# Local attention layer of a decoder: values through DRAM as overlapping key stretches, inverse roots through logarithm and exponential

## The chip, the cores and the metric

One Trainium2 chip, all 8 cores. Cores 0 to 3 work on the first sequence of the batch, 4 to 7 on the second. The metric is the device time of the slowest core, in microseconds; less is better. TensorE is called PE here, VectorE DVE, ScalarE ACT, GpSimd POOL, SyncE SP.

## What is computed

The program is a decoder of four layers on x of shape (2, 512, 128). The change is in one part of the second layer, a stack of six blocks, each of local attention and a gated feed-forward. The reference, cut to that part:

```python
def attn_layer(x, Wqkv, qs, ksc, Wo):           # 16 heads of 64, window w = 32
    q, k, v = heads of x @ Wqkv                 # INNER = 1024 each
    q = l2norm(q) * qs; k = l2norm(k) * ksc     # t / max(norm(t), 1e-12)
    q, k = rotary with xpos scales (q), inverse scales (k)
    # each window of 32 queries sees its own 32 keys and the 32 before them
    sim = einsum('bhwie,bhwje->bhwij', bq, bk2) * 8.0
    sim = where(mask, -big, sim)
    out = einsum('bhwij,bhwje->bhwie', softmax(sim), bv2)
    return out.reshape(b, n, INNER) @ Wo
def ffn_layer(x, g, bln, W1, b1, W2, b2):
    xn = (x - mean) / sqrt(var + 1e-5) * g + bln
    a, gate = split(xn @ W1 + b1)
    return a * gelu(gate) @ W2 + b2
# per block, both on tokens of which half the features are shifted by one
x = x + attn_layer(shift_tokens(x), ...); x = x + ffn_layer(shift_tokens(x), ...)
```

## The kernel before

Every core computes all 512 tokens of its sequence in this part, `l1_ffn`. The work is cut in steps: a step is one tile of 128 tokens in one of the six blocks, 24 in all (`STEPS`), `tile(u) = u % 4`, `depth(u) = u // 4`. Each engine has one list of instructions, written out by a loop over s of 27 passes. In pass s four steps are in flight: step a = s is projected, rotated and scaled; step b = s - 1 has its heads transposed (`turn_heads`) and its scores made; step c = s - 2 has its probabilities transposed (`turn_probs`), applied (`apply`) and projected out (`project_out`); step e = s - 3 goes through the feed-forward. Within a pass the order on each engine is the order of the calls in that loop. It can't be changed at run time: an instruction that waits holds all behind it. Semaphores, one for each kind of result, carry the dependences; `x.then_inc(name, 1)` counts up and `wait_ge(name, n)` waits.

What touches the change:

- Queries and keys. `project(a, kind)` makes 1024 columns of queries (kind 0) or keys (kind 1) in PSUM banks 0 and 1. ACT squares them (`make_square`, L2035), DVE multiplies them with the rotary table (`take_rotations`, L2156 to L2158) into `rows` and `sined`, sums the squares (`sum_squares`, L2163). POOL adds the two parts (`add`, L2260) and multiplies with the inverse lengths (`scale`, L2255). The inverse lengths come from a square root on ACT (`root_lengths`, L2029), a floor and a reciprocal on DVE (`invert_lengths`, L2132, L2134).
- Values. They are never made. In the first two tiles of a block `value_products` multiplies each head's value weights with its output weights (16 products of 128x128, L1863), and the results are kept in `Wvo`. `turn_windows` (L1871) transposes the tokens of each window's 64 keys, ACT copies them (`copy_windows`), and `apply` (L1939) multiplies the probabilities with them in two halves of two windows. The outcome `y` has 16 heads of 128 features. `project_out` (L1949) is then 16 products of 128x128 weights with 128 columns. The second half of `apply` follows the scores, since it uses the same banks, 6 and 7, after ACT has copied the first (`copy_y`, L2079).
- Scores. `scores` opens with two products that write the band mask (L1905) and then makes 64 small ones (L1911, 64x32 weights, 64 columns). It waits for `gated`, which DVE's `gate(e)` (L2181) counts up: banks 2 and 3 are shared with the feed-forward. DVE then takes the maximum (L2187), subtracts it (L2191), ACT takes the exponential, DVE sums (L2138) and scales (`scale_probs`, L2142 and L2144).
- Layer norm of the feed-forward. Centring and variance on PE (L1955, L1960), root on ACT (`root_std`, L2054), reciprocal on DVE (`invert_std`, L2171), spreading over the partitions on PE (L1964), `gain_norm` on DVE (L2175), `shift_norm` on ACT, `widen` (L1975) and `narrow` (L1985) on PE.
- Tables. `core.bring_table` (L210) is a tiny ACT instruction that makes the load of a function's table fall at a chosen place. A pass has four loads: Gelu after `root_std`, Sqrt ahead of `copy_windows`, Exp ahead of `take_exp`, Sqrt behind it.
- Weights of the next block are fetched by SP while the present one runs; SP has nothing else to do in this part.

A matrix product in fp32 is recorded as two matmuls and two weight loads.

## Time and profile before

| | us |
|---|---|
| median of 3 runs | 1542.7 (1537.04 to 1566.61) |
| the profiled execution | 1526.16 |
| its span on the slowest core (core 3) | 1524.4 |
| spans of the eight cores | 1500.2 to 1524.4 |
| busy in the span: PE / DVE / ACT / POOL | 1185.5 / 857.1 / 797.4 / 277.8 |
| DMA, mean of the span | 40 GB/s |

Busy time is the time in which an engine had at least one instruction running. The profile is of one execution; the median is of others, 1.1% above it. The span is the first to the last instruction on core 3. The granted clock is the share of TensorE's full 2.4 GHz that the chip allowed.

### The profile page before, as it was taken

The page shows a single profiled execution, that of the slowest core. Times are in us where ns is not written, and L with a number is a line of the kernel's source. Part 1 is how long each engine was busy: PE and PEld are TensorE (multiplying, and loading weights), DVE is VectorE, ACT ScalarE, POOL GpSimd, SP SyncE. Part 2 cuts the span into 40 slices and gives each one's busy share as a digit, 9 for nine tenths or more (in the row PEclk, how much of TensorE's full clock was granted, in tenths as well). Part 3 has the DMA queues.
Part 4 walks back from the last instruction along what each step waited for, and adds up shares of the span by engine and source line. Part 5 has one row for each costly group of instructions (what it writes and reads, how often), then busy time and mean ns, then how long its engine had stood idle before and what let it go on. Part 6 is the DMA issues. An engine that isn't in the chain of part 4 may idle for free. (4 is left out here: it accounts for less than half of the span.)

```text
span 1524.4 us, 27005 instructions; the slowest of 8 cores (1500.2 to 1524.4 us)
## 1 busy us (share of the span) xinstructions
PE 1185.5 (78%) x9908; PEld 846.7 (56%) x9908; DVE 857.1 (56%) x1956; ACT 797.4 (52%) x1559; POOL 277.8 (18%) x195
## 2 busy tenths in 40 slices
PE   4796789974979678898898889988443888859864
PEld 2685565643546356666566666767321445626753
DVE  4432335644845378777777877783233984335342
ACT  3211332224857357777777777776322876515332
POOL 1220000000000253543445354430000000001010
PEclk8785679986989699999999999999655998869885
DMA  2000028001000011010101100000159303100000
GB/s 57 11 1 1 1 65 249 1 22 62 1 1 1 32 43 33 29 47 30 46 2 44 33 29 16 2 2 2 33 166 243 111 2 96 75 1 1 1 1 3
DMA packets 42132, 60.75 MB, mean 40 GB/s; under 512 B 7207, under 2 KB 33569, under 8 KB 40689
## 3 DMA queue, kind: packets, MB, share of 16 engines
q1 hardware_dynamic: 40769, 58.51, 13.1%
q8 instruction: 81, 1.33, 0.4%
q10 hardware_dynamic: 1232, 0.50, 0.2%
q14 instruction: 50, 0.41, 0.1%
HBM read 47.93 MB, written 11.08 MB: 39 GB/s over the span
## 5 line engine op out<-in xcount | busy, mean ns | idle before, releaser
L2260 POOL TENSOR_TENSOR rows<-rows,sined 128x1024 f32<-128x1024 f32 x48 | 113.0, 2354 | 217.5 <-DVE sined L2158 217.5
L210 ACT ACT_TABLE_LOAD x104 | 133.4, 1283 | 32.4 <-PEq L145 30.7
L1525 PE MATMUL ps<-work,prob 128*128 128x128 f32 (+1 forms) x768 | 124.3, 289 | 18.2 <-ACT prob L1563 10.3
L1525 PEld LDWEIGHTS ps<-work,prob 128*128 128x128 f32 (+1 forms) x768 | 98.2, 151 | 59.8 <-ACT prob L1563 35.8
L1851 PE MATMUL ps<-Wqk,shifted 128*128 128x512 f32 x192 | 99.2, 642 | 17.1 <-DVE sined L2158 13.9
L1589 DVE TENSOR_REDUCE top<-ps 128x1 f32<-128x512 f32 (+1 forms) x128 | 72.7, 580 | 62.3 <-PE ps L1516 62.1
L2255 POOL TENSOR_TENSOR rows<-rows,lengths 128x1024 f32<-128x1024 f32 x48 | 91.1, 1901 | 60.2 <-DVE lengths L2134 58.5
L1563 ACT ACTIVATE prob<-ps,top 128x154 f32<-128x154 f32 (+1 forms) x192 | 83.7, 495 | 21.3 <-DVE top L1589 20.8
L1949 PE MATMUL ps<-y,Wvo 128*128 128x128 f32 x768 | 91.4, 277 | 0.7 <-ACT y L2079 0.7
L1436 POOL MEMSET values<- 77x1024 f32 (+1 forms) x3 | 3.7, 1233 | 483.3 <-PEq L145 483.3
L1949 PEld LDWEIGHTS ps<-y,Wvo 128*128 128x128 f32 x768 | 87.6, 192 | 2.7 <-ACT y L2079 1.1
L1516 PE MATMUL ps<-keys,queries 72*128 72x512 bf16 x128 | 53.6, 429 | 44.5 <-DMA keys<-keys_parts 26.1
L1490 ACT COPY turned<-ps 128x512 f32<-128x512 f32 (+1 forms) x128 | 73.8, 578 | 22.8 <-PE ps L1525 22.4
L2079 ACT COPY y<-ps 128x512 f32<-128x512 f32 x96 | 51.6, 589 | 58.4 <-PE ps L1939 58.4
L2035 ACT ACTIVATE square<-ps 128x1024 f32<-128x1024 f32 x48 | 49.2, 1025 | 53.5 <-PE ps L1851 53.5
L2144 DVE TENSOR_TENSOR prob<-prob,sums 128x1024 f32<-128x1024 f32 x24 | 75.3, 3139 | 0.8
L2156 DVE TENSOR_TENSOR rows<-ps,table 128x1024 f32<-128x1024 f32 x48 | 58.5, 1220 | 27.1 <-ACT square L2035 27.1
L1894 PE MATMUL ps<-work,rows 128*128 128x128 f32 x384 | 55.7, 279 | 7.1 <-POOL rows L2255 5.8
L1280 ACT ACTIVATE gated<-ps 128x512 f32<-128x512 f32 x36 | 21.5, 597 | 74.0 <-PE ps L1237 74.0
L1851 PEld LDWEIGHTS ps<-Wqk,shifted 128*128 128x128 f32 x192 | 34.2, 198 | 46.7 <-issue 28.3
L1894 PEld LDWEIGHTS ps<-work,rows 128*128 128x128 f32 x384 | 44.2, 142 | 26.4 <-POOL rows L2255 10.1
L2163 DVE TENSOR_REDUCE lengths<-square 128x16 f32<-128x1024 f32 x48 | 57.9, 1206 | 0.0
(544 smaller groups left out, 2665.5 us busy)
## 6 DMA issues: line engine op xcount, KB each, us to landing
relative<-rows SPq DMA_DIRECT2D x32, 288.0 KB, 5.2
window<-relative SPq DMA_DIRECT2D x16, 512.0 KB, 6.9
Wqk<-in_L_ffn_Wqk SPq DMA_DIRECT2D x6, 1024.0 KB, 5.6
WvT<-in_L_ffn_WvT SPq DMA_DIRECT2D x6, 512.0 KB, 3.7
Wo<-in_L_ffn_Wo SPq DMA_DIRECT2D x6, 512.0 KB, 4.7
gate<-in_L_ffn_gate SPq DMA_DIRECT2D x9, 256.0 KB, 8.2
up<-in_L_ffn_up SPq DMA_DIRECT2D x9, 256.0 KB, 8.3
down<-in_L_ffn_down SPq DMA_DIRECT2D x9, 256.0 KB, 9.1
```

The source lines that it names most:

```text
L210: self.nc.scalar.activation(self.spare[:, self.tables - 1:self.tables], self.const["cols"][:, 0:1], func)
L1490: copy(turned[:, quad % 2, h % QUAD:h % QUAD + G, :, P * t:P * t + P], turned_at(i)).then_inc(done, 1)
L1525: mm = nc.tensor.transpose(turned_at(i)[:, g, k, :], prob[:, i % PR, g, a:a + m], core.const["ident"])
L1563: ins = nc.scalar.activation(prob[:, i % PR, g, :], src[:, g, :], ACT.Exp, bias=top[:, i % PR, g:g + 1])
L1589: nc.vector.reduce_max(best, score(i), AX, negate=True).then_inc(max_found, 1)
L1851: mm = nc.tensor.matmul(core.bank(half), xs[:, depth(s) % 2, WIN + P * tile(s):WIN + P * tile(s) + P], Wqk[:, depth(s) % 2, first:first + ...
L1894: mm = nc.tensor.transpose(core.bank(bank)[:, P * c:P * c + P], rows[:, (2 * u + side) % 4, P * (4 * part + c):P * (4 * part + c) + P], co ...
L1949: mm = nc.tensor.matmul(small(0), Wvo[:, depth(u) % 2, g, :], y[:, g, :], start=(g == 0), stop=(g == H16 - 1))
L2144: nc.vector.tensor_tensor(by_head(prob), by_head(prob), per_head(sums), ALU.mult).then_inc(probs_scaled, 1)
L2156: nc.vector.tensor_tensor(out, a, tab(0, 0, D64), ALU.mult)
L2255: nc.gpsimd.tensor_tensor(a, a, per_head(lengths[:, u % 2, kind, :]), ALU.mult).then_inc(scaled, 1)
L2260: nc.gpsimd.tensor_tensor(a, a, sined[:, kind, :], ALU.add).then_inc(added, 1)
```

## The change

All of it is in `l1_ffn`, its weights and their layout.

1. The values are made: `project_values` multiplies the tokens with the value weights in banks 0 and 1, behind `apply` and ahead of `scores`. ACT copies them to SBUF (`copy_values`), SP stores them in a scratch tensor in DRAM, waits for the store, and reads them back as four overlapping stretches of 64 keys for each tile, their first 512 columns to partitions 0 to 63 and the others to 64 to 127 (`of_windows`). The next `project(a, 0)` waits for `values_copied` instead of the rotations. `value_products`, `turn_windows` and their copies go.
2. `apply` is one piece of 64 small products (64x64 weights, 32 columns), ahead of the scores, and waits for `windows_loaded`. `y` has 8 chunks of 128, and `project_out` 8 products.
3. The inverse lengths are exp(-0.5 ln(max(sum, 1e-24))), the floor on DVE ahead of `gate`, the functions on ACT. The inverse deviation is likewise exp(-0.5 ln(var + eps)), all on ACT. DVE's reciprocals for both go. Of the four calls of `bring_table` two are left: Gelu, and Exp ahead of the lengths.
4. SP's list holds the weights of the next block (tokens' weights in tile 0, the others in tile 3) between the stores and loads of the values.

```diff
@@ -1821,21 +1821,39 @@
         small = lambda i: core.bank(5)[:, P * i:P * i + P]
         per_head = lambda a: a.unsqueeze(2).broadcast_to([P, H16, D64])
 
+        def of_windows(u, odd):
+
+            return (by_window[D64 * odd:D64 * odd + D64, u % 2],
+                    bass.AP(scratch, P * tile(u) * INNER + BLK * odd, [[INNER, LOOK], [WIN * INNER, PER_TILE], [1, BLK]]))
+
         @block.sync
         def _(sp):
-            for d in range(1, DEPTH):
-                if d >= 2:
-                    sp.wait_ge(made, 2 * TILES * (d - 1))
-                    sp.wait_ge(table_made, 2 * d)
-                for dst, src in for_tokens(d):
-                    sp.dma_start(dst, src).then_inc(tokens_loaded, 16)
-                sp.wait_ge(product_made, 2 * d)
-                for dst, src in for_values(d):
-                    sp.dma_start(dst, src).then_inc(values_loaded, 16)
-                if d >= 2:
-                    sp.wait_ge(x_added, TILES * (d - 1))
-                for dst, src in for_ffn(d):
-                    sp.dma_start(dst, src).then_inc(ffn_loaded, 16)
+            sp.dma_start(scratch.ap()[0:WIN, :].rearrange("t c -> (t c)").rearrange("(p a b) -> p a b", p=P, a=WC), k[:, :, 0:WIN]).then_inc(edge_stored, 16)
+            sp.wait_ge(edge_stored, 16)
+            for s in range(STEPS):
+                d = depth(s) + 1
+                if tile(s) == 0 and d < DEPTH:
+                    if d >= 2:
+                        sp.wait_ge(values_made, TILES * (d - 1))
+                        sp.wait_ge(table_made, 2 * d)
+                    for dst, src in for_tokens(d):
+                        sp.dma_start(dst, src).then_inc(tokens_loaded, 16)
+                if tile(s) == TILES - 1 and d < DEPTH:
+                    if d >= 2:
+                        sp.wait_ge(x_added, TILES * (d - 1))
+                    for dst, src in for_ffn(d):
+                        sp.dma_start(dst, src).then_inc(ffn_loaded, 16)
+                sp.wait_ge(values_copied, s + 1)
+                if s >= 2:
+                    sp.wait_ge(windows_loaded, 32 * (s - 1))
+                sp.dma_start(scratch.ap()[WIN + P * tile(s):WIN + P * tile(s) + P, :], values[:, s % 2]).then_inc(values_stored, 16)
+                sp.wait_ge(values_stored, 16 * (s + 1))
+                if s >= 2:
+                    sp.wait_ge(y_done, s - 1)
+                for odd in range(2):
+                    dst, src = of_windows(s, odd)
+                    sp.dma_start(dst, src).then_inc(windows_loaded, 16)
+            sp.wait_ge(windows_loaded, 32 * STEPS)
 
         @block.tensor
         def _(pe):
...
                     pe.wait_ge(x_shifted, 2 * (s - TILES + 1))
-                if s or kind:
-                    pe.wait_ge(rotated, 2 * s + kind)
+                if kind:
+                    pe.wait_ge(rotated, 2 * s + 1)
+                elif s:
+                    pe.wait_ge(values_copied, s)
                 for half in range(2):
                     first = INNER * kind + BLK * half
                     mm = nc.tensor.matmul(core.bank(half), xs[:, depth(s) % 2, WIN + P * tile(s):WIN + P * tile(s) + P],
-                                          Wqk[:, depth(s) % 2, first:first + BLK], start=True, stop=True)
+                                          Wqkv[:, depth(s) % 2, first:first + BLK], start=True, stop=True)
                 mm.then_inc(made, 1)
 
-            def value_products(d, r):
-                if d and r == 0:
-                    pe.wait_ge(values_loaded, 32 * d)
-                if d or r:
-                    pe.wait_ge(heads_copied, 4 * (TILES * d + r - SCORES) + 3)
-                for i in range(4):
-                    for odd in range(2):
-                        half = slice(D64 * odd, D64 * odd + D64)
-                        mm = nc.tensor.matmul(core.bank(6 + odd)[:, P * i:P * i + P], WvT[half, 4 * r + i, :], Wo[half, 4 * r + i, :], start=True, stop=True)
-                mm.then_inc(product_made, 1)
-
-            def turn_windows(u):
-                pe.wait_ge(heads_copied, 4 * u + 4)
-                for j in range(PER_TILE):
-                    b = PER_TILE * tile(u) + j
-                    for odd in range(2):
-                        mm = nc.tensor.matmul(core.bank(4)[LOOK * odd:LOOK * odd + LOOK, P * j:P * j + P], xs[:, depth(u) % 2, WIN * b:WIN * b + LOOK],
-                                              core.const["ident"], start=True, stop=True)
-                mm.then_inc(windows_turned, 1)
+            def project_values(s):
+                pe.wait_ge(rotated, 2 * s + 2)
+                for odd in range(2):
+                    first = 2 * INNER + BLK * odd
+                    mm = nc.tensor.matmul(core.bank(odd), xs[:, depth(s) % 2, WIN + P * tile(s):WIN + P * tile(s) + P],
+                                          Wqkv[:, depth(s) % 2, first:first + BLK], start=True, stop=True)
+                mm.then_inc(values_made, 1)
 
             def turn_heads(u, i):
...
@@ -1915,38 +1920,35 @@
             def turn_probs(u, i):
                 if i == 0:
                     pe.wait_ge(probs_scaled, u + 1)
-                weights_made = live(u + VALUES) and tile(u + VALUES) < 2
-                if weights_made:
-                    pe.wait_ge(product_copied_v if i else product_copied_a, 2 * depth(u + VALUES) + tile(u + VALUES) + 1)
-                elif live(u + 1):
+                if live(u + 1):
                     pe.wait_ge(heads_copied, 4 * (u + 1) + 2 + i)
                 elif live(u - 1):
-                    pe.wait_ge(y_copied_b if i else y_copied_a, 2 * u)
+                    pe.wait_ge(y_copied, 2 * (u - 1) + 1 + i)
                 for c in range(4):
                     mm = nc.tensor.transpose(core.bank(6 + i)[:, P * c:P * c + P], prob[:, P * (4 * i + c):P * (4 * i + c) + P], core.const["ident"])
                 mm.then_inc(probs_turned, 1)
 
-            def apply(u, r):
-                if r == 0:
-                    pe.wait_ge(probs_copied, 2 * u + 2)
-                    pe.wait_ge(windows_copied, u + 1)
-                else:
-                    pe.wait_ge(y_copied_a, 2 * u + 1)
-                    pe.wait_ge(y_copied_b, 2 * u + 1)
-                for j in range(2 * r, 2 * r + 2):
-                    for odd in range(2):
-                        half = slice(D64 * odd, D64 * odd + D64)
-                        mm = nc.tensor.matmul(core.bank(6 + odd)[:, BLK // 2 * (j % 2):BLK // 2 * (j % 2) + BLK // 2].rearrange("p (m q) -> p m q", m=WC),
-                                              xwin[half, u % 2, j, :], turned[half, :, WIN * j:WIN * j + WIN], start=True, stop=True)
+            def apply(u):
+                pe.wait_ge(probs_copied, 2 * u + 2)
+                pe.wait_ge(windows_loaded, 32 * (u + 1))
+                for i in range(4):
+                    for j in range(PER_TILE):
+                        for low in range(2):
+                            for odd in range(2):
+                                half, m = slice(D64 * odd, D64 * odd + D64), 4 * low + i
+                                mm = nc.tensor.matmul(core.bank(6 + odd)[D64 * low:D64 * low + D64, P * i + WIN * j:P * i + WIN * j + WIN],
+                                                      by_window[half, u % 2, j, D64 * m:D64 * m + D64], turned[half, m, WIN * j:WIN * j + WIN], start=True, stop=True)
                 mm.then_inc(y_done, 1)
 
             def project_out(u):
+                if depth(u) and tile(u) == 0:
+                    pe.wait_ge(ffn_loaded, 64 * depth(u))
                 if live(u - 1):
                     pe.wait_ge(gained, u)
                 for odd in range(2):
-                    pe.wait_ge(y_copied_b if odd else y_copied_a, 2 * u + 2)
-                    for g in range(odd, H16, 2):
-                        mm = nc.tensor.matmul(small(0), Wvo[:, depth(u) % 2, g, :], y[:, g, :], start=(g == 0), stop=(g == H16 - 1))
+                    pe.wait_ge(y_copied, 2 * u + 1 + odd)
+                    for i in range(4 * odd, 4 * odd + 4):
+                        mm = nc.tensor.matmul(small(0), Wo[:, depth(u) % 2, i, :], y[:, i, :], start=(i == 0), stop=(i == WC - 1))
                 mm.then_inc(projected, 1)
...
@@ -2011,12 +2009,11 @@
                 if live(e):
                     widen(e)
                 if live(c):
-                    apply(c, 0)
+                    apply(c)
+                if live(a):
+                    project_values(a)
                 if live(b):
-                    turn_windows(b)
                     scores(b)
-                if live(c):
-                    apply(c, 1)
                 if live(e):
                     narrow(e)
                 if live(c):
@@ -2024,9 +2021,11 @@
 
         @block.scalar
         def _(act):
-            def root_lengths(u):
-                act.wait_ge(summed, 2 * u + 2)
-                nc.scalar.activation(lengths[:, u % 2], lengths[:, u % 2], ACT.Sqrt).then_inc(rooted, 1)
+            def invert_lengths(u):
+                act.wait_ge(floored, u + 1)
+                nc.scalar.activation(lengths[:, u % 2], lengths[:, u % 2], ACT.Ln).then_inc(logged, 1)
+                act.wait_ge(logged, u + 1)
+                nc.scalar.activation(lengths[:, u % 2], lengths[:, u % 2], ACT.Exp, scale=-0.5).then_inc(inverted, 1)
 
             def make_square(s, kind):
                 act.wait_ge(made, 2 * s + kind + 1)
...
@@ -2034,24 +2033,24 @@
                     act.wait_ge(summed, 2 * s + kind - 1)
                 nc.scalar.activation(square[:, kind, :], made_in, ACT.Square).then_inc(squared, 1)
 
-            def copy_products(d, r):
-                act.wait_ge(product_made, 2 * d + r + 1)
-                nc.scalar.copy(Wvo[:, d % 2, 4 * r:4 * r + 4, :], four(6)).then_inc(product_copied_a, 1)
+            def copy_values(s):
+                if s >= 2:
+                    act.wait_ge(values_stored, 16 * (s - 1))
+                act.wait_ge(values_made, s + 1)
+                nc.scalar.copy(values[:, s % 2], made_in).then_inc(values_copied, 1)
 
             def square_centre(u):
                 if depth(u) and tile(u) == 0:
-                    act.wait_ge(ffn_loaded, 48 * depth(u))
+                    act.wait_ge(ffn_loaded, 64 * depth(u))
                 act.wait_ge(centred, u + 1)
                 nc.scalar.activation(csquare, small(1), ACT.Square).then_inc(centre_squared, 1)
                 nc.scalar.activation(hold, small(1), ACT.Copy, scale=vec[:, depth(u) % 2, 0:1]).then_inc(held, 1)
 
-            def copy_windows(u):
-                act.wait_ge(windows_turned, u + 1)
-                nc.scalar.copy(xwin[:, u % 2], four(4)).then_inc(windows_copied, 1)
-
-            def root_std(u):
+            def invert_std(u):
                 act.wait_ge(var_done, u + 1)
-                nc.scalar.activation(std, small(2)[:, 0:1], ACT.Sqrt, bias=eps).then_inc(std_rooted, 1)
+                nc.scalar.activation(std, small(2)[:, 0:1], ACT.Ln, bias=eps).then_inc(std_logged, 1)
+                act.wait_ge(std_logged, u + 1)
+                nc.scalar.activation(std, std, ACT.Exp, scale=-0.5).then_inc(std_inverted, 1)
 
             def copy_heads(u, i):
...
@@ -2109,29 +2105,21 @@
                     copy_probs(c, 1)
                 if live(e):
                     take_gelu(e)
+                if live(a):
+                    core.bring_table(ACT.Exp)
+                    invert_lengths(a)
                 if live(c):
-                    copy_y(c, 0)
+                    copy_y(c)
                 if live(a):
-                    core.bring_table(ACT.Sqrt)
+                    copy_values(a)
                 if live(b):
-                    copy_windows(b)
-                if live(a):
-                    root_lengths(a)
-                if live(c):
-                    copy_y(c, 1)
-                if live(b):
-                    core.bring_table(ACT.Exp)
                     take_exp(b)
-                    core.bring_table(ACT.Sqrt)
 
         @block.vector
         def _(dve):
-            def invert_lengths(u):
-                dve.wait_ge(rooted, u + 1)
-                one = lengths[:, u % 2]
-                nc.vector.tensor_scalar(one, one, 1e-12, None, ALU.max).then_inc(floored, 1)
-                dve.wait_ge(floored, u + 1)
-                nc.vector.reciprocal(one, one).then_inc(inverted, 1)
+            def floor_lengths(u):
+                dve.wait_ge(summed, 2 * u + 2)
+                nc.vector.tensor_scalar(lengths[:, u % 2], lengths[:, u % 2], 1e-24, None, ALU.max).then_inc(floored, 1)
 
             def sum_probs(u):
                 dve.wait_ge(probs_ready, u + 1)
...
@@ -2214,22 +2194,17 @@
                 if live(c):
                     scale_probs(c)
                 if live(e):
-                    invert_std(e)
-                if live(a) and tile(a) < 2:
-                    copy_products(depth(a), tile(a))
-                if live(e):
                     gain_norm(e)
                 if live(a):
                     sum_squares(a, 0)
                     take_rotations(a, 1)
+                if live(a):
+                    sum_squares(a, 1)
+                    floor_lengths(a)
                 if live(e):
                     gate(e)
-                if live(a):
-                    sum_squares(a, 1)
                 if live(b):
                     take_max(b)
-                if live(a):
-                    invert_lengths(a)
                 if live(e):
                     add_ffn(e)
                 if live(b):
```

## Rows read from the trace of the kernel before

**Rows 1.** Windows by stretch, core 3: engines' busy us, granted clock, DMA share, GB/s.
```profile
514.00:568.00 54.00, 38.30 (x431) 21.80 (x432) 34.43 (x40) 23.18 (x40) 30.63 (x16) 0.83 0.16 53
568.00:1013.00 445.00, 393.12 (x5181) 295.72 (x5181) 342.71 (x494) 336.08 (x613) 196.54 (x129) 1.00 0.09 27
```

**Rows 2.** Timeline of a steady step: start us, us, engine, line, operation, [idle before].
```profile
674.02 0.94 PE L1985 MATMUL ps<-prod,W 128*128 128x128 f32 x6
...
674.86 3.81 PE L1949 MATMUL ps<-y,Wvo 128*128 128x128 f32 x32
...
678.51 1.88 PE L1851 MATMUL ps<-Wqk,shifted 128*128 128x512 f32 x4
...
681.49 1.23 DVE L2156 TENSOR_TENSOR rows<-ps,table 128x1024 f32<-128x1024 f32 x1 [0.72 <-ACT square L2035]
...
684.10 3.32 DVE L2144 TENSOR_TENSOR prob<-prob,sums 128x1024 f32<-128x1024 f32 x1
...
687.87 1.04 PE L1926 MATMUL ps<-work,prob 128*128 128x128 f32 x8
688.07 0.29 DVE L2175 TENSOR_TENSOR hold<-ps,hold 128x128 f32<-128x128 f32 x1
...
688.85 1.60 PE L1975 MATMUL ps<-xn,W 128*128 128x128 f32 x12
...
690.38 1.13 PE L1939 MATMUL ps<-turned,windows 64*128 64x256 f32 x8
...
691.56 1.07 ACT L2079 COPY y<-ps 128x512 f32<-128x512 f32 x2 [0.86 <-PE ps L1939]
691.73 0.85 DVE L2181 SCALAR_TENSOR_TENSOR prod<-ps,vec,gelu 128x128 f32<-128x128 f32 x3
691.89 2.36 POOL L2260 TENSOR_TENSOR rows<-rows,sined 128x1024 f32<-128x1024 f32 x1 [5.55 <-DVE sined L2158]
...
692.73 0.59 PE L1905 MATMUL ps<-band,ident 128*128 128x512 bf16 x2 [0.19 <-DVE prod L2181]
...
693.25 1.48 PE L1911 MATMUL ps<-keys,queries 64*32 64x64 f32 x128
...
694.66 1.13 PE L1939 MATMUL ps<-turned,windows 64*128 64x256 f32 x8
```

**Rows 3.** DVE timeline: the first, fourth and last step's rotation, the stage's last addition.
```profile
519.52 1.22 DVE L2156 TENSOR_TENSOR rows<-ps,table 128x1024 f32<-128x1024 f32 x1 [5.23 <-ACT square L2035]
...
571.58 1.22 DVE L2156 TENSOR_TENSOR rows<-ps,table 128x1024 f32<-128x1024 f32 x1 [0.72 <-ACT square L2035]
...
1013.24 1.23 DVE L2156 TENSOR_TENSOR rows<-ps,table 128x1024 f32<-128x1024 f32 x1 [0.72 <-ACT square L2035]
...
1077.16 0.35 DVE L2195 SCALAR_TENSOR_TENSOR work<-ps,vec,work 128x128 f32<-128x128 f32 x1 [1.74 <-PE ps L1985]
```

**Rows 4.** Waits of PE from 560 to 1000 us: total us, times, longest.
```profile
PE ps L1911 <- issue: 6.2, 4, 1.9
```

**Rows 5.** Timeline: floor and scaling beside POOL and without it.
```profile
528.91 2.35 POOL L2260 TENSOR_TENSOR rows<-rows,sined 128x1024 f32<-128x1024 f32 x1 [4.55 <-DVE sined L2158]
...
530.26 1.04 DVE L2132 TENSOR_SCALAR lengths<-lengths 128x32 f32<-128x32 f32 x1 [0.30 <-ACT lengths L2029]
...
1027.66 0.17 DVE L2132 TENSOR_SCALAR lengths<-lengths 128x32 f32<-128x32 f32 x1
...
1034.55 1.23 DVE L2144 TENSOR_TENSOR prob<-prob,sums 128x1024 f32<-128x1024 f32 x1
```

**Rows 6.** Groups by line, ACT: busy us, mean ns.
```profile
L210 ACT ACT_TABLE_LOAD x104 | 133.4, 1283 | 32.4 <-PEq L145 30.7
```

**Rows 7.** DMA issues by line: count, KB each, median us to landing.
```profile
window<-relative SPq DMA_DIRECT2D x16, 512.0 KB, 6.9
...
WvT<-in_L_ffn_WvT SPq DMA_DIRECT2D x6, 512.0 KB, 3.7
```

**Rows 8.** DMA queues of the page: packets, MB, share.
```profile
q8 instruction: 81, 1.33, 0.4%
```

78 lines of the change are left out of this document (32 added, 46 removed).

## Prediction

> **What bounds the kernel now.** I read the windows by stretch first: the local layer (`l1_ffn`) runs from about 514 to 1078 us of the slowest core's 1524.4 us, and in its long middle the clock granted to TensorE is 1.00, the higher of its two levels, 2.4 GHz [rows 1]. No engine is full there: PE 393, DVE 343, ACT 336, POOL 197 of 445 us. So something goes round through the engines, and what counts is the length of one round. The second view is the timeline of a steady step, from one start of `take_rotations(a, 0)` to the next, read by asking at each start who released it [rows 2]. From that start to the end of `scale_probs`: 681.49 to 687.42 = 5.93. From there, all on DVE, to the start of `gate`: 691.73, 4.31. From there to the band product that opens `scores`: 1.00. Band and scores up to the second half of `apply`: 1.93. That half 1.1 (it takes 1.13 and overlaps its successor a little), `narrow` 0.84 (674.02 to 674.86), `project_out` 3.65 (to 678.51), `project(a, 0)` and the square up to the next rotation 2.98 (to 681.49). Sum: 21.74. Twenty steps from 571.58 to 1013.24 take 441.66 us, 22.08 each [rows 3]; the difference is four pauses in `scores`, 6.2 us in all, whose releaser is called "issue" [rows 4]. 441.66 - 6.2 over 20 is 21.77: the chain closes.
>
> ACT is not in that round except for one square, so neither its table loads nor its copies set the step now.
>
> **Part 1: the deviation.** `invert_std` leaves DVE. Today the reciprocal follows `scale_probs`, PE spreads it and DVE waits: `gain_norm` starts at 688.07, 0.65 after the end of `scale_probs` [rows 2]. After the change ACT has the inverse long before, and PE spreads it while DVE is still in `scale_probs`, so `gain_norm` starts at once: -0.65 on the round. The copies of the products on DVE and ACT fall in today's wait and are worth nothing more.
>
> **Part 2: the lengths.** `sum_squares(a, 1)` and a floor of 128x32 now stand ahead of `gate`, and `scores` waits for `gate`. The bare price would be 1.2 + 0.2. But the floor comes just when POOL runs `add(a, 1)`. In the first step the same instruction, same operands, met the same POOL operation: POOL ran 528.91 to 531.26, the floor started 530.26 and took 1.04 instead of the usual 0.17, ending with POOL's [rows 5]. `scale_probs` tells the same story: 3.32 beside `add(a, 0)` [rows 2], 1.23 in a later step when POOL is quiet [rows 5]. So from now on I let the floor wait in every step for the end of `add(a, 1)`. From the start of `gain_norm` to the end of the rotations (0.08 before POOL's start at 691.89) it is 3.74 [rows 2]. With E the end of `scale_probs`: rotations end E+3.74, POOL from E+3.82 for 2.36 to E+6.18, `gate` from about E+6.22, and 1.00 later, E+7.22, the scores may begin. Today they begin at 4.31 + 1.00 = E+5.31. So parts 1 and 2 together cost +1.91. Without the block it would be E+3.74 + 1.13 + 0.17 + 1.00, some E+6.05.
>
> On ACT the root, and two of the four tables a step, give way to Ln and Exp. A load is 1.28 us [rows 6]. ACT's work after the floor: two small functions (to E+6.9), two copies of y (1.07 together [rows 2]; to E+8.0), the copy of the values (twice as wide as one of y, so 1.07 again; E+9.0). PE wants y at `project_out` and banks 0 and 1 at the next `project`, which by the sum below are at E+10.0 and E+11.8. So two loads saved are worth nothing, and there are 2 us of cover.
>
> **Part 3: values instead of products.** PE loses `value_products` and `turn_windows` (no part of the round: they lie where PE waits for `gate`), and the second half of `apply` behind the scores: -1.1. `project_out` has 8 products instead of 16, all of the same form: -3.65/2 = -1.82. It gains `project_values`, two products of the form of `project` (1.88 [rows 2]), and an `apply` of 64 small products, 64x64 weights by 32 columns, ahead of the scores. The nearest row is `scores`: 64 products of 64x32 by 64 columns, each recorded as two, 128 records in 1.48 us [rows 2]. Half the columns each, so at best 1.3; half as many fit side by side and their weights are twice as wide, so a factor of two, 3.0, at the other end, and 5.9 if both factors multiply. I take 2.0, nearest to the row. When is it free? `turn_probs` can start at E+0.1, `widen` 0.98 later (687.87 to 688.85), `apply` 1.53 later (to 690.38) [rows 2]: E+2.61. With A for `apply`, the values are done at about E+4.7+A, including 0.2 for a change of form. The scores are held to E+7.22 by `gate` anyway: A is free up to 2.5, and beyond it costs its excess in every step. Bounds: 0 at 1.3, +0.5 at 3.0.
>
> **Part 4: the way through DRAM.** SP stores 512 KB of values and reads back two stretches of 512 KB for each tile, besides the weights, whose bytes stay the same. A 512 KB weight takes 3.7 us to land, the strided 512 KB read from a scratch tensor 6.9 [rows 7]. Lower bound 3.7 + 3.7, upper 6.9 three times in a row, 20.7, with 2 for issuing; I take 15. The values are copied at E+9.0 of one step and needed by `apply` at E+2.6 two steps later, 35 us on. Only the store is waited for in the queue itself (the next step's store waits behind it, and the weights in tiles 0 and 3 wait ahead). Even 23 hides. It costs from 35 us of latency on, or when SP's own waiting exceeds a step. Cost: 0. The 128 KB of zeros ahead of the first tile are stored once, before anything waits for them.
>
> **The sum.** New step: 5.93 + 7.22 + 1.93 + 0.84 + 1.83 + 2.98 = 20.73, against 21.74: -1.01. DVE alone behind the scores (`take_max`, `add_ffn`, subtraction, `add_attention`, `sum_probs`) ends 0.5 before the next rotation, so nothing else comes late. Twenty steps: -20. The pauses I leave at 6. Start: 519.52 to 571.58 [rows 3] are three steps of filling; the first now contains the projection and copy of the values before `project(1, 0)` (the granted clock of this stretch is 0.83 on the mean [rows 1], and at its lower level the projection takes 3.7 instead of 1.9; with the copy's 1.1, +5), the next two lose the halved `project_out` and shorter waits (-1.5 and -2): +1.5. End: from 1013.24 to 1077.16 [rows 3] three steps without rotations, so without part 2's price: `project_out` -1.8 three times, the split `apply` and its wait for y -1.5 twice, one more table load on the path +1.3: -7. In all -20 + 1.5 - 7 = -26, say -27 with part 1 in the last steps. The profiled execution took 1526.16 us (1524.4 of span and 1.8 around it), so 1499; the median of the runs shown is 1542.7, 1.1% above it, and 1542.7 - 27 = 1516.
>
> **The rivals.**
> The floor isn't blocked (the single instance was chance). For it: only one clean instance with this instruction. Against: `scale_probs` in all steady steps. Scores then begin when PE is ready, E+6.7: -0.5 to -0.8 a step, -13 to -16 more: 1501.
> Ln and Exp don't share a table. The trace has no Ln at all. Then ACT loads two more ahead of `make_square(a, 1)` (2.6 us, of which some 2 are covered: +0.5 a step) and two ahead of the lengths (covered): 1516 + 10 = 1526. The Trainium skill, ScalarE: Activation LUTs, section Table sets: the hidden batching unit, says that one set holds both; no run here shows it yet. By that rule this case falls away and there are two loads a step.
> TensorE's instructions come too slowly. They arrive through a queue of their own, 81 packets of 16 KB in the whole run [rows 8], and `scores` takes 256 of them (128 products, 128 weight loads) in 1.5 us; four of twenty steps paused there for up to 1.9 [rows 4]. After the change two such bursts lie in each step. If every step pauses once in the scores, +1.9 x 20 less the 6 counted: 1516 + 32 = 1548, no change.
> `apply` is dear, the slower side: if its small products don't run side by side as the scores do, A is 5.9 (both factors), 3.4 beyond its cover, in all 21 steps with it ahead of the scores: +71, 1587. It decides from A = 2.5 + 27/21 = 3.8 (gain gone); from 5.3 on the kernel is slower by 2%. Against it: the scores' 1.48 us for the same number of products on the same rows of the array.
> The DMA chain late: needs 35 us where I count 15.
>
> **How the numbers follow.** Forecast 50%, 1516, its own spread 1506 to 1527 from A and the ends of the stage. Floor free 9%; separate tables 7%; instruction pauses 13%; `apply` dear 8%; DMA 2%; and 11% for both ends being better than I count. About 2% (31 us) is what a measurement tells from no change, so the edge is at 1512: a third of the forecast's spread lies below it, with the free floor and the better ends 0.36 faster. Same: two thirds of the forecast, tables, pauses: 0.52. Slower: 0.12 (`apply`, DMA, doubled pauses). Range: down to a free floor with no pauses, 1492, up to pauses in every step, 1550.
>
> **What would show it.** Right: rotation to rotation 20.7; floor about 1.1 to 1.4 instead of 0.17, ending with POOL's `add`; `gain_norm` with no wait; two table loads a step; `project_out` 1.8; PE idle before the band product, waiting for DVE. Wrong: the 64 small products take over 2.5 us and the scores follow PE's own work; "issue" pauses in most steps; `apply` waiting for a DMA; four loads a step; a granted clock below 1.00 in the middle stretch.

## The result and the profile after

The changed kernel takes as long as the one before, if anything a little longer: ratio 1.0038, 95% interval 1.002 to 1.0055 (medians 1542.0 and 1536.8 us, 20 runs each), where 1516 and a gain of 27 us were forecast. The profiled execution took 1541.6 us, 1539.9 of span on core 4. In it the local layer starts 9 us later than in the execution shown of before (first rotation at 527 instead of 519 us, medians of the cores); with the same code ahead of it, it starts at 517 to 519 us in eleven of the twelve kernels of this study, and in the twelfth (11) what was added there moves it. The 20 runs of before that were made beside those of the changed kernel have a median of 1536.8 too, 10.6 above the execution shown. So that lateness isn't the change's, and the comparison is made inside the layer. The rows are of core 3, as before. Executions in which the cores of one die were granted a lower clock are left out of the ratios; kernel 8 has no others, so its figures below are of cores 4 to 7 (granted clock in the 20 steps 0.97, on cores 0 to 3 it was 0.90).

Windows by stretch (engines' busy us, granted clock, DMA share, GB/s), against [rows 1]:

```profile
580.00:1016.00 436.00, 367.29 (x6680) 262.37 (x6679) 352.65 (x440) 367.54 (x601) 195.49 (x128) 0.98 0.37 102
```

From the fourth rotation to the last PE is busy for 22 us less than before (368 against 390), ACT for 34 more (368 against 334), DMA has four times the share, and the granted clock is 0.98 where it was 1.00. The first, fourth and last step's rotation and the stage's last addition, against [rows 3]:

```profile
524.76 1.23 DVE L2144 TENSOR_TENSOR rows<-ps,table 128x1024 f32<-128x1024 f32 x1 [5.23 <-ACT square L2034]
...
580.04 1.22 DVE L2144 TENSOR_TENSOR rows<-ps,table 128x1024 f32<-128x1024 f32 x1
...
1016.28 1.23 DVE L2144 TENSOR_TENSOR rows<-ps,table 128x1024 f32<-128x1024 f32 x1 [0.47 <-ACT square L2034]
...
1081.65 0.35 DVE L2175 SCALAR_TENSOR_TENSOR work<-ps,vec,work 128x128 f32<-128x128 f32 x1 [1.74 <-PE ps L1985]
```

A steady step, answering to [rows 2] and to the floor of [rows 5]. It runs from 798.37 to 819.53, 21.16 us:

```profile
798.37 1.23 DVE L2144 TENSOR_TENSOR rows<-ps,table 128x1024 f32<-128x1024 f32 x1 [0.47 <-ACT square L2034]
...
800.72 1.28 ACT L2051 ACT_TABLE_LOAD   x1
...
802.30 1.28 ACT L2053 ACT_TABLE_LOAD   x1
...
803.81 1.28 ACT L210 ACT_TABLE_LOAD   x1
...
805.22 1.01 ACT L2034 ACTIVATE square<-ps 128x1024 f32<-128x1024 f32 x1
806.12 0.39 ACT L2063 ACTIVATE xn<-hold,vec 128x128 f32<-128x128 f32 x1
...
808.42 1.28 ACT L210 ACT_TABLE_LOAD   x1
...
809.93 1.28 ACT L2026 ACT_TABLE_LOAD   x1
...
811.47 1.28 ACT L2028 ACT_TABLE_LOAD   x1
```

```profile
800.99 3.31 DVE L2132 TENSOR_TENSOR prob<-prob,sums 128x1024 f32<-128x1024 f32 x1
804.37 0.29 DVE L2155 TENSOR_TENSOR hold<-ps,hold 128x128 f32<-128x128 f32 x1
...
806.25 1.22 DVE L2144 TENSOR_TENSOR rows<-ps,table 128x1024 f32<-128x1024 f32 x1 [0.47 <-ACT square L2034]
...
808.75 2.36 POOL L2235 TENSOR_TENSOR rows<-rows,sined 128x1024 f32<-128x1024 f32 x1 [5.54 <-DVE sined L2146]
...
809.83 1.31 DVE L2122 TENSOR_SCALAR lengths<-lengths 128x32 f32<-128x32 f32 x1
811.07 0.85 DVE L2161 SCALAR_TENSOR_TENSOR prod<-ps,vec,gelu 128x128 f32<-128x128 f32 x3
```

```profile
800.85 1.98 PE L1871 MATMUL ps<-Wqkv,shifted 128*128 128x512 f32 x4 [0.61 <-DVE sined L2146]
803.85 0.49 PE L1966 MATMUL ps<-work,std 128*128 128x128 f32 x2 [1.02 <-ACT std L2053]
804.35 1.09 PE L1928 MATMUL ps<-work,prob 128*128 128x128 f32 x8
806.57 1.59 PE L1975 MATMUL ps<-xn,W 128*128 128x128 f32 x12 [1.12 <-ACT xn L2063]
808.09 2.07 PE L1939 MATMUL ps<-turned,by_window 64*64 64x32 f32 x128
...
812.07 0.59 PE L1910 MATMUL ps<-band,ident 128*128 128x512 bf16 x2
...
814.77 1.95 PE L1951 MATMUL ps<-y,Wo 128*128 128x128 f32 x16
```

What to see: **six** table loads in one step, against four before. Each Ln has one, and so has the Exp right behind it. Three of them (800.72 to 805.1) stand ahead of the second square; the square starts at 805.22, though its projection ends 2.4 us before (802.83). So the second rotation waits 0.47 for it, xn comes at 806.12, and PE waits 1.12 for xn. The floor takes 1.31 and ends with POOL's add, as forecast. The band product comes 7.77 after the end of `scale_probs` (804.30), where the forecast had 7.22, and it follows PE's own products: `gate` has ended at 811.92, the values' projection only at 812.07. The waits of PE in the 436 us (total us, times, longest), against [rows 4], and groups of ACT in the same stretch, of the form of [rows 6] (L2053, L2026 and L2028 have x20 each too):

```profile
PE ps L1975 <- ACT xn L2063: 22.5, 20, 1.1
PE ps L1966 <- ACT std L2053: 20.4, 20, 1.0
...
PE ps L1916 <- issue: 3.4, 2, 1.9
```

```profile
L210 ACT ACT_TABLE_LOAD x40 | 51.3, 1283 | 0.7
L2051 ACT ACT_TABLE_LOAD x20 | 25.7, 1283 | 0.4
```

The transfers (KB, median us to land), against [rows 7]; the instruction queue q8 moved 95 packets, against 81 in [rows 8]:

```profile
by_window<-values_of_tokens SPq DMA_DIRECT2D x48, 512.0 KB, 6.8
values_of_tokens<-values SPq DMA_DIRECT2D x24, 512.0 KB, 2.8
```

No product waits for them. The account, in medians over the eight cores, for all kernels of the study. *Round* is the shortest step, *20 steps* from the fourth rotation to the last, *fill* from the first to the fourth (the steps count from 0), *tail* from the last to the stage's last addition. *Issue* adds PE's idle time called issue in the 20 steps; *stretched* adds what groups of matmuls took beyond the shortest of the same line and size, where that was over a quarter and over 0.4 us.

| kernel | round | 20 steps | fill | tail | issue | stretched |
|---|---|---|---|---|---|---|
| before | 21.70 | 440.0 | 52.2 | 62.3 | 4.9 | 0 |
| changed | 21.15 | 439.8 | 56.6 | 65.4 | 8.5 | 6.2 |
| 1, no logarithm | 20.43 | 430.3 | 54.8 | 59.0 | 15.6 | 5.0 |
| 2, values alone | 22.32 | 461.4 | 57.5 | 59.3 | 10.4 | 19.9 |
| 3, logs alone | 24.25 | 498.3 | 60.2 | 72.5 | 7.5 | 13.6 |
| 4, no value traffic | 21.15 | 435.2 | 56.4 | 65.9 | 4.0 | 6.5 |
| 5, values, early inverse | 20.17 | 412.0 | 54.9 | 59.5 | 5.9 | 1.4 |
| 6, and late add | 18.67 | 390.5 | 53.7 | 57.5 | 10.6 | 3.3 |
| 7, before, late add | 19.95 | 412.6 | 52.0 | 60.8 | 7.2 | 1.3 |
| 8, logs alone, no logarithm | 23.42 | 488.6 | 54.4 | 65.7 | 4.0 | 7.8 |
| 9, no logarithm, no floor | 19.62 | 410.9 | 54.7 | 59.5 | 11.7 | 3.4 |
| 10, half apply | 20.42 | 415.3 | 54.0 | 55.6 | 4.9 | 0.8 |
| 11, shifted queue | 20.42 | 428.7 | 57.0 | 60.0 | 14.1 | 5.5 |
| 12, no logarithm, no traffic | 20.42 | 422.0 | 54.8 | 57.6 | 8.8 | 2.1 |

Fill, 20 steps and tail add up to 554.5 before and 561.8 after, +7.3, which lies within the measured interval (+3 to +8.5 us). The round gave 20 x 0.55 = 11.0 us, and all of it went to longer steps (+10.8), the fill (+4.4) and the tail (+3.1).

### The profile page after: what moved, and what is told of

Read it like the earlier page. It is cut to its first block and busy times, and to the rows that moved or that the text cites. A ratio compares the mean times of both kernels' runs of the same rounds, so it can differ in the third digit from the quotient of the medians.

```text
span 1539.9 us, 30685 instructions; the slowest of 8 cores (1522.9 to 1539.9 us)
## 1 busy us (share of the span) xinstructions
PE 1171.6 (76%) x11732; PEld 815.5 (53%) x11732; DVE 870.0 (56%) x1896; ACT 839.0 (54%) x1548; POOL 277.6 (18%) x195
## 5 line engine op out<-in xcount | busy, mean ns | idle before, releaser
L1871 PE MATMUL ps<-Wqkv,shifted 128*128 128x512 f32 x192 | 96.6, 627 | 24.0 <-DVE sined L2146 19.2
L1516 PE MATMUL ps<-keys,queries 72*128 72x512 bf16 x128 | 52.6, 421 | 44.0 <-DMA keys<-keys_parts 26.5
L2167 DVE TENSOR_REDUCE top<-ps 128x16 f32<-128x1024 f32 x24 | 29.4, 1225 | 72.7 <-PE ps L1916 72.7
L1975 PE MATMUL ps<-xn,W 128*128 128x128 f32 (+1 forms) x288 | 47.6, 328 | 24.5 <-ACT xn L2063 24.5
L1871 PEld LDWEIGHTS ps<-Wqkv,shifted 128*128 128x128 f32 x192 | 33.5, 195 | 53.5 <-issue 27.5
L2082 ACT ACTIVATE prob<-prob 128x1024 f32<-128x1024 f32 x24 | 25.4, 1058 | 62.2 <-DVE prob L2171 62.2
L1975 PEld LDWEIGHTS ps<-xn,W 128*128 128x128 f32 (+1 forms) x288 | 41.7, 218 | 29.8 <-ACT xn L2063 29.8
L1879 PE MATMUL ps<-Wqkv,shifted 128*128 128x512 f32 x96 | 51.8, 666 | 7.1 <-DVE sined L2146 7.1
## 6 DMA issues: line engine op xcount, KB each, us to landing
Wqkv<-in_L_ffn_Wqkv SPq DMA_DIRECT2D x6, 1536.0 KB, 10.6
```

What stands on the lines that cost most here:

```text
L1871: mm = nc.tensor.matmul(core.bank(half), xs[:, depth(s) % 2, WIN + P * tile(s):WIN + P * tile(s) + P], Wqkv[:, depth(s) % 2, first:first + ...
L1975: mm = nc.tensor.matmul(core.bank(3 - half)[0:m, P * j:P * j + P], W1[:, depth(u) % 2, first:first + m], xn, start=True, stop=True)
```

## Experiments

### 1. No logarithm

```
-  activation(lengths, lengths, ACT.Ln)            -  activation(std, small(2), ACT.Ln, bias=eps)
+  activation(lengths, lengths, ACT.Copy)          +  activation(std, small(2), ACT.Identity, bias=eps)
```

> This kernel is the changed one with Copy and Identity where it has its two Ln functions; it leaves the logarithm out of the inverse lengths and deviations, and keeps both Exp. Theory A (Ln and Exp do not share a table; the changed kernel loads six tables a step): two loads a step are left, Exp and Gelu, the square of project(a, 1) is no longer late, and the undisturbed round falls from 21.15 to 20.7 us, the forecast's 20.73. Twenty steps give -8, and in the last three steps PE waits for the deviation 2.6 us less each time, -7; in all 15 to 18 us less than the changed kernel, some 10 less than before, ratio 0.993. Rival B (the loads are covered, and the 0.4 us come from the floor, the gate or the small products): round 21.15 as now, ratio 1.004 less the last steps' 7 us, 1.000.

Measured: ratio 0.9918 (0.9871 to 0.9965), 12 us less than before and 18 less than the changed kernel. Two loads a step are left. A step of it, ACT and PE:

```profile
730.36 0.20 ACT L2053 ACTIVATE std<-std 128x1 f32<-128x1 f32 x1
730.58 1.28 ACT L210 ACT_TABLE_LOAD   x1
...
732.33 1.02 ACT L2034 ACTIVATE square<-ps 128x1024 f32<-128x1024 f32 x1 [0.25 <-PE ps L1871]
```

```profile
733.82 1.09 PE L1928 MATMUL ps<-work,prob 128*128 128x128 f32 x8 [1.30 <-DVE prob L2132]
734.75 1.49 PE L1975 MATMUL ps<-xn,W 128*128 128x128 f32 x12
...
740.80 0.59 PE L1910 MATMUL ps<-band,ident 128*128 128x512 bf16 x2 [0.65 <-DVE prod L2161]
```

The square now waits for its projection, widen for nothing, and the band product for `gate` alone, 7.04 after the end of `scale_probs`. This is the round as forecast, its price 20.43 instead of 20.73. Theory A holds, and the four extra loads cost more than it said: 0.72 a round, 6.4 in the tail, 1.8 in the fill. But of the 25.4 us that the round now gives against before, 16 are lost again in longer steps: see 4 and 10 to 12.

### 2. Values alone

```
   ACT:  Sqrt table; root_lengths(a); copy_y; copy_values; Exp table; take_exp; Sqrt table
   DVE:  ... invert_std; gain_norm; sum_squares(a, 0); take_rotations(a, 1);
         gate; sum_squares(a, 1); take_max; invert_lengths(a); add_ffn ...
```

> The changed kernel's values (products of 64x64x32, way through DRAM, project_out of 8) with the roots, reciprocals, table loads and the order on VectorE of the kernel before (gate ahead of the second sum of squares). If the halves act as the forecast reads the round, the scores wait for TensorE itself: turn_probs 0.45 after the end of scale_probs, widen, the small products 2.0 and the values 1.98 put the band product at about E+6.9 (E the end of scale_probs) instead of E+7.8, and the round is 5.93 + 6.9 + 1.93 + 0.84 + 1.83 + 2.98 = 20.4; up to 20.7 if the inverse lengths, later by take_max, hold up the turned heads. Ratio 0.990 to 0.994 against before. Rival: the values half is what costs (the pauses called issue, 8 to 11 of 20 steps instead of 3): the pauses stay at 13 to 18 us and take most of it, ratio 0.993 to 1.000.

Measured: ratio 1.0133 (1.0103 to 1.0163), round 22.32. Neither theory expected this. PE works without a gap from the spreading of the deviation to the end of `project_out`, the band product comes 6.8 after the end of `scale_probs`, and then:

```profile
726.75 1.23 DVE L2172 TENSOR_REDUCE top<-ps 128x16 f32<-128x1024 f32 x1 [2.53 <-PE ps L1916]
...
728.53 1.90 POOL L2237 TENSOR_TENSOR rows<-rows,lengths 128x1024 f32<-128x1024 f32 x1 [3.77 <-DVE lengths L2123]
...
730.91 0.29 POOL L2252 COPY shifted<-work 64x128 f32<-64x128 f32 x1
...
731.25 1.98 PE L1871 MATMUL ps<-Wqkv,shifted 128*128 128x512 f32 x4 [1.89 <-POOL shifted L2252]
```

The next projection waits 1.89 us for POOL's shift, which stands behind a scale that waited for inverse lengths made after `take_max`. With `project_out` halved, the projection comes up early enough to meet it. The changed kernel doesn't wait there; its floor comes before `gate`. Kernel 5 tests that.

### 3. Logarithms alone

```
   before, with invert_lengths and invert_std by Ln and Exp on ACT,
   sum_squares(a, 1) and the floor ahead of gate; the products of weights, turned windows and split apply stay
```

> The kernel before with the logarithms and exponentials alone: its products of the value weights, turned windows and split second half stay. Theory: the floor ends with POOL's add and holds gate to E+6.2, TensorE has nothing to do meanwhile, so the scores begin about 1.9 later than before, 7.2 to 7.8 after the end of scale_probs instead of 5.3: round 23.65 to 24.2 against 21.74, and six table loads a step. Twenty steps +38 to +48 and the last steps +6: ratio 1.028 to 1.036. Rival (the floor is blocked but what follows has slack, the loss is only the table loads): round 22.2, ratio 1.010.

Measured: ratio 1.0504 (1.047 to 1.0538), round 24.25. The theory's upper end for the round; the time is beyond its range, as stretched matmuls (13.6), fill (+8.0) and tail (+10.2) come on top of 20 x 2.55 = 51. PE has its halves of `apply` and the turned windows done early and then waits for `gate`, up to 1.8 us in a step and 21.0 in the twenty.

So the halves do not add: +1.3% and +5.0% alone, +0.4% together. The early floor keeps the next step's `project(a, 0)` from waiting for POOL, and the values' products fill the time in which PE would wait for the floor.

### 4. No value traffic

```
+                if s >= 2:
+                    sp.wait_ge(y_done, s - 1)
+                    continue
                 store; read; read
```

(the wait for `values_copied` stands ahead of the weights' loads, and the waits of PE and ACT count to two tiles)

> The changed kernel without the stores and reads of the values from the third tile on; it leaves them out, so all tiles use the first two tiles' values. Every product, copy and other function stays. Theory C (the pauses called issue come from TensorE's own number of instructions): 8 to 11 long steps of 20 on each core as now, ratio 1.004, equal to the changed kernel within 3 us. Theory D (the transfers of the values, 1.5 MB a step on the same DMA engines, delay the fetch of TensorE's instructions): 3 or 4 long steps of 20 as before, 9 to 12 us less than the changed kernel, ratio 0.997.

Measured: ratio 1.0059 (1.0026 to 1.0091), by the runs no better than the changed kernel, though the 20 steps of its profile are 4.6 us shorter (435.2); round 21.15. The part 4 of the forecast, cost 0, holds for the round. Issue pauses were 4.0 instead of 8.5 at the median, but the cores range from 1.5 to 9.0 against 3.7 to 12.6, too close to tell here; 12 asks again.

### 5. Values alone, inverse lengths early

```
-  sum_squares(a, 1); take_max(b); invert_lengths(a)       -  take_exp(b); bring_table(ACT.Sqrt)
+  sum_squares(a, 1); invert_lengths(a); take_max(b)       +  take_exp(b)
```

> Values alone with two things moved: the inverse lengths on VectorE stand ahead of take_max, in the 2.5 us in which it waited for the scores, and the Sqrt table is loaded at the root of the deviation and no longer behind take_exp. Theory E (values alone lost 1.89 us a step because POOL's shift, which the next project(a, 0) needs, stood behind a scale that waited for the inverse lengths behind take_max; the logarithms' early floor hid this in the changed kernel): project(a, 0) follows project_out at once and the round falls from 22.32 to 20.4. Nothing blocks gate, and TensorE works without a gap from turn_probs to project(a, 0). Twenty steps give 40 us against before's 435 less pauses; with the pauses at 12 to 20 us, ratio 0.985 to 0.992 against before. Rival (something else in the values half holds the round, such as the 64 small products or the clock): round 22 and ratio 1.01.

Measured: ratio 0.9776 (0.9735 to 0.9816), round 20.17; better than expected by 0.2 a round and by few pauses.

```profile
770.23 1.90 POOL L2235 TENSOR_TENSOR rows<-rows,lengths 128x1024 f32<-128x1024 f32 x1 [0.51 <-DVE lengths L2122]
...
774.16 1.88 PE L1871 MATMUL ps<-Wqkv,shifted 128*128 128x512 f32 x4
```

The inverse stands in the gap of DVE, POOL is done in time, and the projection follows PE's own work. Theory E holds, for the two things moved together. The kernel has the values of the change with the roots of before, and is 2.6% faster than the changed kernel (0.9776 / 1.0038 = 0.974).

### 6 and 7. POOL's add behind scale_probs

```
+                    if live(a - VALUES):
+                        pool.wait_ge(probs_scaled, a - VALUES + 1)
                     add(a, 0)
   6 also, on ACT: make_square(a, 1); shift_norm; copy_probs ahead of the Gelu table
```

> As the run before it, and POOL's add(a, 0) waits for the end of scale_probs; ScalarE takes the second square, xn and the copies of the turned probabilities ahead of the Gelu table. Theory F (VectorE's instructions on tiles in SBUF stand still while POOL works, its reductions and those that read PSUM do not): scale_probs falls from 3.3 to 1.2 to 1.9 us; turn_probs then waits for project(a, 1) instead, and the round is 18.9 to 19.1. Ratio 0.965 to 0.975. Rival (POOL's add, later, blocks the second rotation or the next reductions as long as it blocked scale_probs): round 20.4 or more, no gain over the run before it.

> The kernel before with POOL's add(a, 0) waiting for the end of scale_probs and nothing else changed. Theory F: scale_probs 1.2 to 1.9 instead of 3.3, round 20.0 to 20.6 instead of 21.74 (the Gelu table on ScalarE and project(a, 1) on TensorE then come last ahead of turn_probs), ratio 0.975 to 0.985. Rival: the add blocks what follows instead, round 21.7, ratio 1.00.

Measured: 6, ratio 0.9632 (0.9595 to 0.9669), round 18.67, the fastest kernel of this study; 7, ratio 0.9793 (0.9739 to 0.9847), round 19.95. The same rows in 6:

```profile
698.09 1.22 DVE L2136 TENSOR_TENSOR prob<-prob,sums 128x1024 f32<-128x1024 f32 x1
...
699.39 2.36 POOL L2240 TENSOR_TENSOR rows<-rows,sined 128x1024 f32<-128x1024 f32 x1 [5.45 <-DVE prob L2136]
...
700.39 1.21 DVE L2155 TENSOR_REDUCE lengths<-square 128x16 f32<-128x1024 f32 x1
```

`scale_probs` takes 1.22 instead of 3.31, POOL's add as long as ever, and the reduction beside it its usual 1.21. So it isn't work that DVE must pay for elsewhere: what stands still beside POOL depends on the operation. Theory F holds at both places.

### 8 and 9. The price of the floor

```
   8: kernel 3 with Copy and Identity for Ln        9: kernel 1 without floor_lengths
```

> The logarithms alone (on the kernel before), with Copy and Identity in place of Ln; it leaves the logarithm out. It shows the price of the floor and the second sum of squares ahead of gate by itself. The forecast's sum gives 21.74 + 1.91 = 23.65. By what the run without logarithms showed (band product 7.0 after the end of scale_probs) 23.5, 0.7 less than with the four extra loads. Rival (the loads had no part in it): 24.25 as with Ln.

> The run without logarithms, and without the floor on VectorE; it leaves out the logarithm and the floor. The forecast's part 2 says that the floor, blocked by POOL's add, holds gate back. In the run without logarithms TensorE waited 0.65 us of each round for gate, and the floor took 1.31. If that is right, gate starts 1.2 us earlier, TensorE never waits for it, and the round falls from 20.42 to 19.8. Rival (gate takes the floor's place beside POOL's add and is blocked as long): round 20.4.

Measured: rounds 23.42 and 19.62. Kernels 8 to 12 have no ratio to before (9 to 12 ran once each); their profiles are compared. By 8, parts 1 and 2 of the forecast (the second sum of squares and the blocked floor ahead of `gate`, less the wait of `gain_norm`) cost 23.42 - 21.70 = 1.72 together, where the forecast had 1.91, and the four extra loads 0.83 more. By 9, the floor costs 0.81 of the round of 1, its 1.3 less what the other work of PE covers:

```profile
703.62 1.20 DVE L2147 TENSOR_REDUCE lengths<-square 128x16 f32<-128x1024 f32 x1
704.75 0.85 DVE L2157 SCALAR_TENSOR_TENSOR prod<-ps,vec,gelu 128x128 f32<-128x128 f32 x3
```

`gate` follows the sum at once and isn't slowed beside POOL, and the band product follows PE's own work.

### 10 to 12. Where the pauses come from

```
   10: kernel 1, apply with  for i in range(2)  instead of range(4)
   11: kernel 1, 100 products of one column on PE ahead of the first step
   12: kernel 1 with the edit of 4
```

> The run without logarithms with 32 of the 64 small products of apply; it leaves out the logarithm and half of the heads' values. The pauses called issue came to 12 to 19 us a core in 20 steps there. Theory G (they follow from the number of TensorE instructions in a step): under 8 us. Theory H (they follow from where in a burst the instruction queue happens to run empty, so from the exact positions): any value between 4 and 16, and other places. The round stays at 20.42, since TensorE waits for gate then 1.6 instead of 0.65 us.

> The run without logarithms with 100 products of one column ahead of the stage's first step on TensorE, so that every later instruction stands at another place in the packets of its queue; it leaves out the logarithm. Theory G (number): the pauses stay at 12 to 19 us a core in 20 steps. Theory H (position): they change clearly, to under 10 or over 22 us, or move to other steps and lines. Round 20.42 both ways.

> The run without logarithms, and without the stores and reads of the values from the third tile on; it leaves these out. In the changed kernel the pauses called issue were 3.7 to 12.6 us a core in 20 steps, without the traffic 1.5 to 9.0. Theory D (the traffic delays the fetch of instructions and so lengthens pauses): here 12 to 19 fall to 6 to 11. Theory C (the traffic has no part in it): 12 to 19 as with it. Round 20.42 both ways.

Measured, issue pauses of the eight cores in 20 steps: kernel 1, 12.0 to 18.7; kernel 10, 3.6 to 6.6; kernel 11, 11.9 to 17.7; kernel 12, 3.6 to 11.0. The round is 20.42 in all. PE's waits in kernel 1 and in kernel 10 over the 20 steps of core 3:

```profile
PE ps L1916 <- issue: 8.2, 5, 2.1
PE ps L1939 <- issue: 8.1, 5, 3.0
```

```profile
PE ps L1916 <- issue: 2.8, 2, 1.5
...
PE ps L1939 <- issue: 0.3, 1, 0.3
```

Half the small products of `apply` take two thirds of the pauses away (10). The shifted queue leaves their sum as it was, but moves them (11): in the steps 5, 16 and 19 all eight cores of kernel 1 pause and none of kernel 11; in 3, 12, 15, 18 and 21 all eight of kernel 11, and of kernel 1 only two, in 15 (pauses over 0.5 us). On core 3, step 16 of kernel 1 and step 12 of kernel 11:

```profile
867.42 0.47 PE L1939 MATMUL ps<-turned,by_window 64*64 64x32 f32 x17 [3.03 <-issue]
```

```profile
822.69 0.64 PE L1939 MATMUL ps<-turned,by_window 64*64 64x32 f32 x11 [3.72 <-issue]
```

So each theory has its half: with this one shift, how much is lost didn't change, as G says; where it is lost did, as H says. Without the traffic the pauses are some 7 us shorter, and all eight cores lie below the lowest of kernel 1 (12), so theory D has a part too. It is `apply` that is relieved: its pauses over 0.5 us add up to 40.9 us on the eight cores of kernel 1 and to 0.6 in kernel 12, those in the scores to 65.9 and 46.6. The time of 4 was too coarse to show it. Kernel 10 isn't a clean test of number, as PE also waits 26.5 us for `gate` in its 20 steps, against 9.3 in kernel 1. And number alone doesn't fix the pauses: the changed kernel and kernels 1 and 5 all have 334 matmul records a step, with medians of 8.5, 15.6 and 5.9 (4.5 to 6.3 on the cores of 5). The order of work on ACT and DVE differs there, and nothing here separates that.

## Why the prediction was wrong

**What held.** The round was read rightly: with the extra loads gone, its pieces are 5.93 + 7.04 + 1.93 + 0.77 + 1.79 + 2.98 = 20.44 in kernel 1 (from the end of `scale_probs` to the band product, band and scores, `narrow`, `project_out`, projection and square), where the forecast had 5.93 + 7.22 + 1.93 + 0.84 + 1.83 + 2.98. `gain_norm` starts without a wait (part 1). The floor took 1.31 and ended with POOL's add in the steady steps (part 2). `apply` took 2.00 from its start to the next (part 3). A = 2.0 was picked between 1.3 and 3.0, "nearest to the row", so that it came out to the digit is partly luck. The estimate from the Trainium skill, TensorEngine Tiling (Array Packing), section Tiling Modes, and TensorE: Matmul & The Clock Gate, section LDWEIGHTS, was 2.6; the measurement decides. The way through DRAM was hidden in the round (part 4): 2.8 for the store and 6.8 for the reads, against 15 counted. In the changed kernel itself one sign of being right was missing: PE isn't idle ahead of the band product; its waits lie earlier, for the deviation and xn. In kernel 1 it is idle there, 0.65.

**The step that failed first: "two table loads a step".** Part 2 said that the root and two of four tables give way to Ln and Exp and that the two loads saved are worth nothing. There were six loads, not two. (The sign named in the prediction was four; its rival's own count, two more ahead of the square and two ahead of the lengths, gives six.) The case was named as a rival, at 7% and +10 us; it happened, and cost 18 (kernel 1 against the changed one), of which the round took 14.4, the tail 6.4 and the fill 1.8, less some 5 that the shorter round lost again in pauses. The rival's own term was mis-sized too: it counted 2.6 us of loads with 2 covered, +0.5, and it was +0.72; the ends of the stage it left out. The Trainium skill, ScalarE: Activation LUTs, section Table sets: the hidden batching unit, says that one set holds both functions. Here each Ln and the Exp right behind it was preceded by a load of 1.28 us, and no run shows the two sharing one; the low chance leaned on that rule. The trace of before could not tell, having no Ln; so its chance had no row under it, and 7% was too low for a case that nothing in the profile spoke against.

**The step that failed second: "the pauses I leave at 6".** In 20 steps the surplus over the shortest round was 6.0 before and 16.8 after. Part is issue (+3.6), part are matmuls at the lower clock level (+6.2): in one long step `widen` takes 2.65 where the step above has 1.59,

```profile
762.84 2.65 PE L1975 MATMUL ps<-xn,W 128*128 128x128 f32 x12 [1.13 <-ACT xn L2063]
```

right behind PE's waits for the deviation (1.02) and for xn (1.13); the granted clock is 0.56 over it. Over the whole stretch it is 0.98 after 1.00. On the eight cores 85% of the stretched time is in `widen`, behind these two waits, which the forecast didn't have. In kernel 1, where they are gone, the level falls elsewhere: on core 3 four times, each time behind an issue pause of 1.9 to 3.0. So what PE waits can cost a second time, in products at the lower level. But it isn't the waiting as such: kernels 2 and 3 have 19.9 and 13.6 us stretched, kernel 10 has 0.8, though its PE waits 1.3 for `scale_probs` and 1.3 for `gate` in every step, and kernel 5 has 1.4 with a wait of 1.6 for the deviation. What decides when the level falls stays open. Of the issue part, 10 to 12 show that number, position and traffic have a share, and not why it is 15.6 in kernel 1. The rival "instructions come too slowly" had a cause that 10 to 12 bear out, the right place in part (the scores, but `apply` too), and too large a size: 32 us, where 4 came in the changed kernel and 11 in kernel 1.

**The ends of the stage.** The fill was +4.4 instead of +1.5, of which the loads account for 1.8. The tail was +3.1 instead of -7: it consists of steps without cover, where the deviation's three loads are on the path,

```profile
1059.44 0.79 PE L1966 MATMUL ps<-work,std 128*128 128x128 f32 x2 [2.65 <-ACT std L2053]
```

against 1.12 before. Without them it was -3.3 (kernel 1), half of what was counted.

Together, from the forecast's four terms (-20 round, 0 pauses, +1.5 fill, -7 tail; -26) to kernel 1, which has no extra loads: round -25.4, longer steps +15.7, fill +2.6, tail -3.3; -10.4, or -12.6 by its ratio. The extra loads put 18 on that, and the sum is the changed kernel's +7.3 in the stage and +6 by the ratio. So the 33 us between forecast and result are 18 for the loads, 16 for longer steps, 4 for the tail and 1 for the fill, less 5 for a round that was shorter than counted. The loads and the longer steps are each shown; why the steps grew is shown in part, as said above.

## What to carry to other kernels

Count table loads by function pair from a run before trading roots for logarithms: an Ln and an Exp that alternate brought 1.28 us each, every time. In a steady step the four extra ones cost 0.72 together, in the last three steps, where little covers them, 6.4 us. Look for who is queued behind the instruction that waits: POOL's shift behind a scale (kernel 2), and VectorE standing still beside POOL's add (kernels 6 and 7), were each worth more than the whole change was forecast to give (27 us). Moving two calls freed the one (kernel 5, 3.6% below kernel 2), one added wait the other (kernel 7, 2.1% below before). And judge the halves of a change in both orders: here each half hid the wait that the other made.

## What the runs showed of the hardware

An add of 128x1024 between SBUF tiles on POOL took 2.35 us whatever ran beside it. A multiplication on VectorE between SBUF tiles (`scale_probs`) took 3.31 beside it and 1.22 after it; a 128x32 floor 1.31 instead of 0.17; but a reduction of 128x1024 took 1.21 and the gate, which reads PSUM, 0.85, both as without POOL.

100 products of one column with full 128x128 weights, issued one after the other ahead of the stage (kernel 11), took 42.8 us, 214 ns for each of their 200 records, at a granted clock of 0.50:

```profile
513.51 42.80 PE L1989 MATMUL ps<-work 128*128 128x1 f32 x200 [3.23 <-PEq L145]
```
